# An expert layer's first product in three parts of rounded high and exact low halves

**Profile.** How to read it: one execution, slowest core, us unless ns; L and a number is a source line. 1 busy time by engine, 2 the same in 40 slices (tenths; PEclk the granted TensorE clock), 3 DMA queues, 4 the chain that set the end, 5 groups by cost and what they waited for, 6 DMA issues and landing times. The chain is left out here.

```text
span 1000.1 us, 22768 instructions
## 1 busy us (share of the span) xinstructions
PE 930.6 (93%) x7517; PEld 602.7 (60%) x7517; DVE 673.5 (67%) x2890; ACT 620.0 (62%) x1434; POOL 502.3 (50%) x550
## 2 busy tenths in 40 slices
PE   4957899999999899999999999999998999998997
PEld 3854344555555599999998887544454554454444
DVE  7858888889888522222222224899998899988891
ACT  2422466877777644444444445878887778777775
POOL 7861137677777322222222222467757577755652
PEclk9999888999999999999999999999999899999899
DMA  9676323433433467677777774643334234323110
GB/s 250 221 274 234 141 71 113 127 120 106 140 118 123 162 206 227 225 235 222 230 229 223 219 218 153 172 113 90 100 94 122 69 106 112 105 84 90 56 45 23
DMA packets 95476, 149.20 MB, mean 149 GB/s; under 512 B 11968, under 2 KB 57216, under 8 KB 95360
## 3 DMA queue, kind: packets, MB, share of 16 engines
q1 hardware_dynamic: 74640, 79.62, 26.5%
q0 software_dynamic: 20720, 68.13, 21.5%
HBM read 93.97 MB, written 52.69 MB: 147 GB/s over the span
## 5 line engine op out<-in xcount | busy, mean ns | idle before, releaser
L982 DVE CUSTOM_DVE_ANT_0 masked<-later,ps 128x128 bf16<-128x128 f32 (+3 forms) x1024 | 441.8, 482 | 58.7 <-PE ps L540 53.0
L705 ACT ACTIVATE pp<-ps 128x512 f32<-128x512 f32 (+1 forms) x768 | 372.1, 532 | 155.6 <-PE ps L567 147.9
L540 PE MATMUL ps<-kt,qs 32*128 32x128 f32 (+3 forms) x1024 | 231.9, 415 | 27.7 <-DVE nm L982 23.3
L556 PE MATMUL ps<-qs,kt 32*128 32x384 f32 (+3 forms) x1024 | 245.6, 395 | 8.5 <-ACT pp L705 8.3
L540 PEld LDWEIGHTS ps<-kt,qs 32*128 32x128 f32 x1024 | 116.3, 191 | 205.0 <-DVE nm L982 135.0
L691 ACT ACTIVATE hb<-ps,wt 128x256 f32<-128x256 f32 x284 | 121.8, 474 | 144.9 <-PE ps L492 144.9
L588 PE MATMUL ps<-pp,vv 128*32 128x512 f32 (+3 forms) x2048 | 197.2, 459 | 0.0
L1096 POOL DMA_INDIRECT wt<-in_wpk_dram,widx x71 | 67.3, 948 | 206.4 <-DVE yo L956 205.3
L1112 POOL DMA_INDIRECT gy<-xs,slots x128 | 124.7, 974 | 49.1 <-issue 32.8
L1089 POOL DMA_INDIRECT xs<-xr,slots x128 | 124.5, 972 | 37.4 <-issue 37.4
L556 PEld LDWEIGHTS ps<-qs,kt 32*128 32x128 f32 x1024 | 128.3, 190 | 20.1 <-ACT pp L705 15.7
(11 more groups left out here) (127 smaller groups left out, 948.4 us busy)
## 6 DMA issues: line engine op xcount, KB each, us to landing
qs<-qd SPq DMA_DIRECT2D x64, 256.0 KB
xs<-zt POOLq DMA_DIRECT2D x16, 568.0 KB, 6.6
xg<-xs SPq DMA_DIRECT2D x71, 128.0 KB, 2.2
xs<-yo SPq DMA_DIRECT2D x71, 128.0 KB, 1.7
xr<-in_L_attn_x_dram SPq DMA_DIRECT2D x32, 256.0 KB, 5.0
xhl<-xt SPq DMA_DIRECT2D x16, 512.0 KB, 3.2
xa<-xhl SPq DMA_DIRECT2D x16, 512.0 KB
qd<-qh SPq DMA_DIRECT2D x32, 256.0 KB
```

The costliest lines, as they stand in the source:

```text
L540: t = pe.matmul(ps[:, bank, first:first + cols], qs[r, n_mx % 4, bass.ts(i, P)], kt[r, kb, 0:cols], start=(first == 0), stop=True, skip_gr ...
L556: pe.matmul(ps[:, bank, first:first + T - i * P], kt[r, kb, bass.ts(i, P)], qs[r, n_ex % 4, i * P:T], start=(first == 0), stop=False, skip ...
L705: act.activation(pp[:, g, PP_AT[c]:PP_AT[c] + cols], ps[:, PS_EX + w % RING, 0:cols], ACT.Exp, scale=SCALE)\
L982: r = dve.tensor_tensor_reduce(out=masked[:, w % RING, part], in0=later[:, T - (i + 1) * P:T], in1=ps[:, PS_MX + w % RING, part], scale=-1 ...
```

**Old kernel.**

| what | value |
|---|---|
| median time | 997.12 us |
| profiled execution, its own time and its span | 1001.99 us, 1000.1 us |
| granted TensorE clock, whole span | 0.974 of full |
| expert stage | about 330 to 604 us of the span |
| TensorE busy, 345 to 570 us | 222.95 of 225.00 us, granted clock 1.00 |
| ScalarE, VectorE busy there | 104.17 us, 49.65 us |
| DMA share and rate there | 0.70, 219 GB/s |
| first product (L492), 8 passes a block | 135.6 us busy, 568 passes |
| second product (L502), 16 passes a block | 138.3 us busy, 1136 passes; 1.79 us a block, start to start |
| VectorE's copy of the rows (L949), its sum with b2 (L956) | 425 ns each, 71 of each |
| weights `wt`, issue to landing | 4.5 us median (4.1 to 7.3) |

**Task.**

```python
logits = xf @ Wg + bg                      # xf: 8192 x 128
w = softmax(logits); top_w, top_idx = top_k(w, 2)
cw = top_w, normalised, at its expert's column
for e in range(8):
    h = gelu(xf @ W1[e] + b1[e])           # W1[e]: 128 x 512
    y = h @ W2[e] + b2[e]                  # W2[e]: 512 x 128
    out = out + cw[:, e:e + 1] * y
```

**Patch.** W1 and the transposed rows are each split into a float32r (rounded) high half and the exact rest, and the first product is the sum of three products of halves, with `mm3`, which the kernel uses elsewhere already. ScalarE makes the high half of the weights two blocks ahead, VectorE their low half and both halves of the rows. The rings of weights and rows have five places in place of four.

```diff
-NX = 4
+NX = 5
@@ buffers
-        xbT = B("xbT", [P, 2, BLK])
+        w1h = B("w1h", [P, 2, F], F32R)
+        w1l = B("w1l", [P, 2, F], F32R)
+        xbh = B("xbh", [P, 2, BLK], F32R)
+        xbl = B("xbl", [P, 2, BLK], F32R)
@@ TensorE, first(j)
                     pe.wait_ge(s["xb"], j + 1)
-                    pe.wait_ge(s_wt[j % NX], 16 * (j // NX + 1))
+                    pe.wait_ge(s["w1l"], j + 1)
                     for c in range(FC):
                         if j >= 1:
                             pe.wait_ge(s["hb"], (j - 1) * FC + c + 1)
-                        pe.matmul(ps[:, c, 0:BLK], wt[:, j % NX, bass.ts(c, P)], xbT[:, j % 2, :], start=True, stop=True)\
+                        part = bass.ts(c, P)
+                        mm3(ps[:, c, 0:BLK], w1h[:, j % 2, part], w1l[:, j % 2, part], xbh[:, j % 2, :], xbl[:, j % 2, :])\
                             .then_inc(s["h_ps"], 1)
@@ ScalarE, experts()
+                def high_weights(j):
+
+                    act.wait_ge(s_wt[j % NX], 16 * (j // NX + 1))
+                    if j >= 2:
+                        act.wait_ge(s["h_ps"], (j - 1) * FC)
+                        act.wait_ge(s["w1l"], j - 1)
+                    copy(w1h[:, j % 2, :], wt[:, j % NX, 0:F]).then_inc(s["w1h"], 1)
+
+                high_weights(0)
+                high_weights(1)
                 for j in range(NBLK):
...
+                    if j + 2 < NBLK:
+                        high_weights(j + 2)
@@ VectorE, turn_in(j)
-                    dve.tensor_copy(xbT[:, j % 2, :], misc[:, 0:BLK]).then_inc(s["xb"], 1)
+                    dve.tensor_copy(xbh[:, j % 2, :], misc[:, 0:BLK]).then_inc(s["xbh"], 1)
+                    dve.wait_ge(s["xbh"], j + 1)
+                    dve.tensor_tensor(xbl[:, j % 2, :], misc[:, 0:BLK], xbh[:, j % 2, :].bitcast(F32), ALU.subtract)\
+                        .then_inc(s["xb"], 1)
+
+                def low_weights(j):
+
+                    dve.wait_ge(s_wt[j % NX], 16 * (j // NX + 1))
+                    dve.wait_ge(s["w1h"], j + 1)
+                    if j >= 2:
+                        dve.wait_ge(s["h_ps"], (j - 1) * FC)
+                    dve.tensor_tensor(w1l[:, j % 2, :], wt[:, j % NX, 0:F], w1h[:, j % 2, :].bitcast(F32), ALU.subtract)\
+                        .then_inc(s["w1l"], 1)
@@ VectorE, experts()
+                low_weights(0)
                 turn_in(0)
+                low_weights(1)
                 turn_in(1)
                 for j in range(NBLK):
                     if j + 2 < NBLK:
+                        low_weights(j + 2)
                         turn_in(j + 2)
                     result(j)
```

More of the change, by code:

```diff
@@ L277, in build @@
                  "c_ps", "xo",
-                 "xb_ps", "xb", "h_ps", "hb", "y_ps", "yo",
+                 "w1h", "w1l", "xb_ps", "xbh", "xb", "h_ps", "hb", "y_ps", "yo",
                  "m0", "m1", "fst", "fmv", "fve", "frs", "fnb", "fz", "fg", "fb", "fo")
@@ L497, in second @@
                     pe.wait_ge(s["hb"], (j + 1) * FC)
+                    pe.wait_ge(s_wt[j % NX], 16 * (j // NX + 1))
                     if j >= 2:
```

**Effect.** The edit saved 2.5% of the run time.

The kernel with the change took 973.41 us (median of 4, 971.35 to 975.43) against 995.15 us before (median of 4, 990.53 to 1001.55, the three executions above and one more); the ratio is 0.9751, with a 95% interval of 0.9712 to 0.9791. The ratios are estimates of their own, and the quotient of two medians differs from them by up to 0.3%; here it is 0.978. The profiled executions' spans are 970.7 and 1000.1 us. In the changed kernel L434 to L436 are the three parts of the first product (high by high, high weights by low rows, low weights by high rows), L485 the transposes, L507 the second product, L675 the copy to `w1h`, L977 the subtraction to `w1l`, L966 and L968 the two halves of the rows.

A forecast was written before the change was run, and what follows sets the result against it. TensorE was taken to bound the expert stage. A gain of 0.29 to 0.40 us a block, 21 to 28 us over 71 blocks, less about 1 to 2 us once, led to a likeliest 973 us, range 962 to 988.

The forecast's parts named there:

- The sum: Whole kernel: 21 to 28 us gained over 71 blocks, less about 1 to 2 us once; likeliest 973 us.
- filling the chain: Start of the expert stage: weights, copy, subtraction and first pass cost about 1 to 2 us once.
- The price of a pass: First product: a rounded pass of 256 columns takes 0.11 to 0.12 us, twelve 1.33 to 1.44 us.
- The predicted way to slower: First product: a rounded pass costs 0.216 us, kernel about 1058 us; chance of slower by over 1%: 0.07.
- No wait on TensorE before: Expert stage before the change: one block takes 3.74 us on TensorE, and the trace shows no wait.
- Weights that should just arrive: Weights' supply: they land 4.5 us after issue and, with five places, are issued about 5 us before the copy.
- The engines beside TensorE: Expert stage: added work fits under about 3.4 us a block, ScalarE 2.56 us and VectorE 2.1 us.
- The DMA share: DMA's share of 0.70 would rise to about 0.78.

**Why the prediction was right on the time and where its steps were off.**

**The main cause.** The change made the kernel faster, 973.41 us against 995.15 (ratio 0.9751), because TensorE, which bounds the expert stage, needs less time for the first product. With the eight old float32 passes alone put back, on the high halves, and every added copy, subtraction, wait and place kept, the kernel took 995.84 us, as before the change (995.15 us in four executions, 998.58 us in 25 others); with the twelve rounded passes it took 973.41 us. A block took 3.74 us before and with the old passes, and 3.44 us with the new ones; over 71 blocks that is 21 us, and the stage's length differed by 21.0 us. The gain also needs the fifth place of the rings, without which the changed kernel took 1001.68 us.

**The sum.** The forecast was a gain of 21 to 28 us from the passes, less 1 to 2 us for filling the chain, from 997.12 us; this sum spans 970 to 978 us, and the stated range of 962 to 988 is wider. With the sizes that were measured, 21.0 and 0.2 us, the sum gives 976.3 us. That 973.41 us falls so near to the likeliest 973 is partly luck: the executions of the kernel before alone spread from 990.53 to 1001.55 us.

**The price of a pass.** The forecast took 0.11 to 0.12 us for a rounded pass of 256 columns, from passes of 512 columns that started 0.24 us apart elsewhere in the kernel. Measured: 0.12 us, so 1.43 us for twelve against 1.73 us for the eight of 0.216 us. The gain lay at the low end of the forecast 0.29 to 0.40 us. The predicted way to slower, that a short rounded pass costs as much as an old one, didn't happen. One chunk of the first product took 0.432 us as two float32 passes of 256 columns and takes 0.36 us as three rounded ones. At the full clock of 2.4 GHz 0.432 us are 1037 cycles, about four for each of the 256 columns. The Trainium skill, "FP8 and Floating Point Precision", section "TensorE Precision Notes", counts a true float32 product as four passes of halves through the array; the four cycles a column agree with it.

**No wait on TensorE before.** The forecast read one block and said that nothing waits. Over the whole stage this step was not so: the transposes and their weight loads had waited 15.3 us in 18 waits for rows. That fell to 5.8 us in 2 waits in the changed kernel and to 5.5 us in 2 when the fifth place was added alone to the old one. With the fifth place alone the kernel took 997.5 us, ratio 0.9996 (0.9959 to 1.0033), so the step moved the time by nothing that can be measured, though the stage was 4.9 us shorter in the one trace of it (268.5 against 273.4 us). Whether a part of these waits is in the gain of the change stays open.

**Weights that should just arrive.** The forecast gave this a sentence, and it was closer to the edge than it sounded. ScalarE waited 30.6 us in 39 waits for weights in the changed kernel, and none reached TensorE. The fifth place is what keeps it so: the same change with four places took 1001.68 us (0.2% to 0.9% above the kernel before by its interval), since landing, copy, subtraction, split of the rows, both products and the sum with b2 then close a loop over three blocks in place of four.

**The engines beside TensorE.** The copy of 512 columns took 0.63 us (forecast at most 0.84) and the subtraction 0.68 us (at most 0.85), so ScalarE works 2.2 us and VectorE 1.95 us of the block's 3.44. The Trainium skill, "VectorE: DVE Perf Modes", section "The TRN2 errata — SBUF-src ops pay a fixed extra latency per instruction", has (N + 151) / 0.96 ns for a float32 operation on two tensors; an estimate by it for 512 columns is 691 ns, and the trace's median is 683 ns. The DMA share rose from 0.70 to 0.75, where 0.78 was forecast.

**The start of the stage.** The forecast charged 1 to 2 us for the longer chain to the first product. From the first transposes to the first pass of the second product took 6.54 us before (342.63 to 349.17) and 6.75 us after (341.90 to 348.65), 0.2 us more. So this term was sized too large. The chain is longer, but most of the first products of the two first blocks run while the granted clock is 0.50, and there too the rounded passes cost less: from the first pass of the two blocks to the transposes behind them it took 4.86 us before (344.10 to 348.96) and 4.50 us after (343.94 to 348.44).

**What to carry to other kernels.**

Where TensorE bounds a float32 stage without waits, count the passes times their price from start to start, and not the passes alone: twelve rounded passes of 0.12 us were cheaper here than eight float32 passes of 0.216 us, so three products of rounded and exact halves replaced a float32 product at five sixths of its time. The splitting was free because ScalarE and VectorE had half of each block to spare and the rings a fifth place. Before putting a step between a transfer and its use, add up the loop from the freed place through all that its next content passes to the end that frees a later place, and divide by the blocks between the two ends: three with four places and four with five here, one less than the places, as a block's first product stands ahead of the second product of the block before it. With four places one such loop took 11.72 us, 3.91 us a block, which is more than the 3.44 us that the passes need. That quotient, not any engine's load, decides between the gain (973.41 us with five places) and none (1001.68 us with four). What lies next to the bound shows only when the bound is lowered: taking another third of the passes away gave 19.7 us of 34, as TensorE then began to wait for work behind the weights.

**What the runs showed of the hardware that was not expected.**

A rounded pass of 256 columns took 0.2135 us while the granted clock was 0.50, its lower level of 1.2 GHz (343.9 to 346.4 us, shortly after TensorE had waited 4.3 us for rows) and 0.119 us at the full 2.4 GHz (mean granted clock 1.00 from 345 to 550 us). Half of the first is 0.107 us, so at full clock each pass has about 0.012 us that doesn't show at the slower clock. No run took the order of the passes or their weight loads apart, so its cause is open.

GpSimd's issue of the weights' DMA, which reads the numbers of the rows to fetch (`widx`) from SBUF, the memory that the engines work on, took 1.15 us at the median in the changed kernel and with the old passes put back, and 0.94 us with the four places and with the fifth place alone. It is longer where it begins while VectorE subtracts one SBUF tile from another: at 502.57 us in the changed kernel 0.32 us of such a subtraction was left (502.21 to 502.89). With the low weights' product left out, an issue that began with 0.50 us of one left took 1.32 us (500.14 us, subtraction from 499.95 to 500.64), and one beside no subtraction 0.95 us (503.11 us). With the four places the issue at 502.13 us falls between two such subtractions, and the kernel with the fifth place alone has none. The Trainium skill, "SBUF — State Buffer", section "SBUF: two separate sides", has a VectorE operation with two SBUF inputs and a GpSimd operation that reads SBUF exclude each other, and whichever starts first holds the shared ports for its whole length; the 0.2 and 0.37 us that were added are in line with it. The longer issue is part of the landing of 4.8 us between 345 and 550 us, which was 4.5 us before.
